# A transformer of four cross-attention and feed-forward layers: the two local attentions' first work made in the stage ahead of each, their feed-forward made block by block, and layer 3's first keys made one feed-forward earlier

### What is the reference?

```python
def shift_token(t):
    t1, t2 = jnp.split(t, 2, axis=-1)
    t2 = jnp.pad(t2, ((0, 0), (1, 0), (0, 0)))[:, :-1]
    return jnp.concatenate([t1, t2], axis=-1)

def _layer(x, wqkv, qs, ksc, wo, lg, lb, w1, b1, w2, b2):
    h = shift_token(x)
    qkv = h @ wqkv                      # 128 -> 3 x (8 heads x 64)
    q, k, v = jnp.split(qkv, 3, axis=-1)
    ...
    q = l2norm(q) * qs
    k = l2norm(k) * ksc
    q, k = rotary_xpos(q, k)
    o = local_attention(q, k, v)        # window 64: own window and the one before
    ...
    x = x + o @ wo
    h = shift_token(x)
    h = (h - mu) / jnp.sqrt(var + 1e-05) * lg + lb
    h = h @ w1 + b1
    a, g = jnp.split(h, 2, axis=-1)     # 341 each
    h = a * jax.nn.gelu(g, approximate=False)
    x = x + h @ w2 + b2
    return x

for l in range(DEPTH):                  # DEPTH = 2
    x = _layer(x, ...)
```

### What does the change do?

- The norm that opens the local transformer is made in the wide attention: batch b-1's statistics at step 6 of batch b, its scaling at step 8; only the last batch's come behind the last output. The block for it is gone.
- A new class, `FirstLocal`, holds the local attention's weights and rotation tables and makes its first work: shift and turns of the first four tiles, batch 0's projections, squares, rotation and normalisation. For layer 0 this stands in the wide attention's last batch, for layer 1 in the feed-forward of layer 0 (blocks 2 and 3). The local attention begins with the turns of batch 0's finished queries and keys and batch 1's projections; the other twelve tiles' shift and turns come behind the first scores.
- The feed-forward runs block by block: moments, scaling, turns, hidden products and outputs of neighbouring blocks are interleaved, the outputs are made with tokens on partitions, so that no turning back is needed, and the last sum is added block by block in layer 1.
- Layer 3's first keys are made in layer 0's feed-forward, and moved by DMA in layer 1's local attention. Its split parts have a buffer for each batch. Layer 3's attention uses buffers of the first pairs for its turned probabilities and outputs.

```diff
+class FirstLocal:
+    SHIFT, TURN, QK, V = 0, 1, 2, 2 + 2 * TPB
+    JOBS = V + TPB
...
+    def sum_squares(self, dve, j):
+        m, NH = self.m, self.NH
+        dve.wait_ge(*m.local_squared.after(j + 1))
+        dve.tensor_reduce(self.ss[:, j, :], self.sq[:, j].rearrange("p (h e) -> p h e", e=self.HD), AX.X, ALU.add).then_inc(m.local_summed.sem, 1)
+        dve.wait_ge(*m.local_summed.after(j + 1))
+        dve.tensor_scalar(self.ssc[:, j * 2 * NH:(j + 1) * 2 * NH], self.ss[:, j, :], 1e-24, None, ALU.max).then_inc(m.local_squares_ready.sem, 1)
+    def rotate(self, dve, j, empty):
+        m, NH, HD = self.m, self.NH, self.HD
+        dve.wait_ge(*m.local_tables.after(6))
+        dve.wait_ge(*empty(self.QK + 2 * j + 1))
+        dve.tensor_tensor(self.own[:, j], self.qk[:, j], self.ta[:, :, j, :].unsqueeze(2).to_broadcast([P, 2, NH, HD]), ALU.mult)\
+            .then_inc(m.local_rotated.sem, 1)
+        for w in range(2):
+            for hf in range(2):
+                to, of = slice(32 * hf, 32 * hf + 32), slice(32 - 32 * hf, 64 - 32 * hf)
+                dve.tensor_tensor(self.other[:, j, w, :, to], self.qk[:, j, w, :, of], self.tb[:, w, j, to].unsqueeze(1).to_broadcast([P, NH, 32]),
+                                  ALU.mult).then_inc(m.local_rotated.sem, 1)
+    def normalise(self, dve, j):
+        m, NH = self.m, self.NH
+        flat = lambda t: t[:, j].rearrange("p w h e -> p (w h e)")
+        dve.wait_ge(*m.local_rotated.after(5 * (j + 1)))
+        dve.tensor_tensor(flat(self.own), flat(self.own), flat(self.other), ALU.add).then_inc(m.local_added.sem, 1)
+        dve.wait_ge(*m.local_added.after(j + 1))
+        dve.wait_ge(*m.local_powers.after(j + 1))
+        heads = self.own[:, j].rearrange("p w h e -> p (w h) e")
+        dve.tensor_tensor(heads, heads, self.rn[:, j * 2 * NH:(j + 1) * 2 * NH].unsqueeze(2).to_broadcast([P, 2 * NH, self.HD]),
+                          ALU.mult).then_inc(m.local_normed.sem, 1)
...
+    for_local = {2: [0], 4: [1], 5: [2, 3], 7: [4, 5], 9: [6], 11: [7]}
...
+        if b + 1 == B:
+            jobs += [(LOCAL, b, n) for n in for_local.get(s, ())]
...
+                        out_power(b - 2)
                 split_inv(B - 2)
+                out_power(B - 2)
+                for j in range(TPB):
+                    local.power(pool, j)
                 split_inv(B - 1)
+                out_power(B - 1)
...
+                def out_moments(b):
+                    dve.wait_ge(*empty((OUT, b, 0)))
...
+                        dve.bn_aggr(out_mv[:, t, :], out_st[:, t, :]).then_inc(m.out_moments.sem, 1)
...
+                def out_scale(b):
+                    dve.wait_ge(*m.out_rstd.after(b + 1))
+                    for t in range(TPB * b, TPB * (b + 1)):
+                        dve.tensor_scalar(y[:, t, :], x[:, t, :], out_mv[:, t, 0:1], out_rs[:, t:t + 1], ALU.subtract, ALU.mult)\
+                            .then_inc(m.out_normed.sem, 1)
+                def prepare_local(s):
+                    if s == 1:
+                        dve.wait_ge(*m.out_normed.after(2 * TPB))
+                        local.copy_half(dve)
+                        local.tables(dve)
+                    if s in (7, 9):
+                        local.sum_squares(dve, s // 2 - 3)
+                    if s in (8, 10):
+                        local.rotate(dve, s // 2 - 4, empty_local)
+                    if s in (11, 13):
+                        local.normalise(dve, s // 2 - 5)
...
+                        if s == 6 and b > 0:
+                            out_moments(b - 1)
+                        if s == 8 and b > 0:
+                            out_scale(b - 1)
                         if s == 8 and b + 1 < B:
                             convert_mask(b + 1)
+                        if b + 1 == B:
+                            prepare_local(s)
                         if s == 10 and b + 2 < B:
...
                 for job in behind:
                     drain(job)
+                out_moments(B - 1)
+                out_scale(B - 1)
...
-    AHEAD_OF_LOOP = [(0, f) for f in range(LAST)] + [(1, f) for f in range(QK, TURN)]
+    local = m.local
+    REST = NT - 2 * TPB
+    SHIFTS, TURNS = 2, REST // 4
+    AHEAD_OF_LOOP = [(0, f) for f in range(TURN, V)] + [(1, f) for f in range(QK, TURN)]
...
-                for b in range(2):
-                    at = lambda f: prepared(b, f)
-                    for j in range(TPB):
-                        sum_squares(b, j)
-                        own_part(b, j, at)
-                        if b == 0:
-                            other_half(dve, j, 1)
-                        if (b, j) != (1, 1):
-                            normalise(b, j)
...
+                dve.wait_ge(*m.zeroed.after(10))
                 maxima(0, 0, 0)
+                for j in range(TPB):
+                    sum_squares(1, j)
+                    own_part(1, j, lambda f: prepared(1, f))
+                    if j == 0:
+                        normalise(1, 0)
...
-                for f in range(TURN, LAST):
+                for f in range(TURN, V):
                     pe.wait_ge(*ring.empty(*prepared(0, f)))
                 scores(0, 0, 0)
-                pe.wait_ge(*m.ready_made.after(8))
+                for w in range(SHIFTS):
+                    at, tiles = shifted(w), of_rest(w)
+                    pe.wait_ge(*ring.free(*at))
+                    out = ring.bank(*at[1:])[:, 0:REST // 2 * D // 2].rearrange("p (t e) -> p t e", e=D // 2)
+                    pe.matmul(out, k["shift"], x[:, tiles, D // 2:D], start=True, stop=False)
+                    pe.matmul(out[:, 1:REST // 2:2, :], k["last"], x[:, tiles.start:tiles.stop:2, D // 2:D], start=False, stop=True)\
+                        .then_inc(ring.fills(*at[1:]), 1)
+                pe.wait_ge(*m.unshifted.after(1))
+                for w in range(SHIFTS):
+                    pe.wait_ge(*ring.empty(*shifted(w)))
+                for f in range(TURNS):
+                    at = turned(f)
+                    pe.wait_ge(*ring.free(*at))
+                    for j in range(4):
+                        ins = pe.transpose(ring.bank(*at[1:])[:, j * P:(j + 1) * P], hb[:, 2 * TPB + 4 * f + j, :], k["ident"])
+                    ins.then_inc(ring.fills(*at[1:]), 1)
+                pe.wait_ge(*m.loaded.after(16))
...
-def gelu_ffn(m, layer):
+def gelu_ffn(m, layer, total=None):
...
-    keys = m.first_keys if layer == 1 else None
+    keys = m.first_keys if layer == 0 else None
     if keys:
         keys.takes(d["L3_xattn_wk"], d["L3_xattn_bk"], d["time_bias"])
+    local = m.local if layer == 0 else None
...
+        behind = {(2, 0): [0], (2, 1): [1], (2, 2): [2, 3], (3, 0): [4, 5], (3, 1): [6], (3, 2): [7]} if local else {}
...
+                def product(i, c):
...
+                    dve.wait_ge(*full(n))
+                    dve.scalar_tensor_tensor(out=prod[0:r, c, cols(i)], in0=bank(n)[0:r, :], scalar=b1[0:r, 0, c:c + 1], in1=gate[0:r, c, :],
+                                             op0=ALU.add, op1=ALU.mult).then_inc(drains(n), 1)
...
+                for i in range(2):
+                    moments(i)
+                    scale(i)
+                dve.wait_ge(*m.loaded.after(16 * (3 + 2 * NC)))
+                for i in range(NB):
+                    product(i, 0)
+                    if i + 2 < NB:
+                        moments(i + 2)
+                    if local and i == 3:
+                        local.sum_squares(dve, 0)
+                    product(i, 1)
+                    if i + 2 < NB:
+                        scale(i + 2)
+                    if local and i == 3:
+                        local.rotate(dve, 0, empty_local)
+                        local.sum_squares(dve, 1)
+                    product(i, 2)
+                    if i == 0:
+                        dve.wait_ge(*m.bias_loaded.after(16))
+                    add_bias(i)
+                    if i > 0:
+                        add_output(i - 1)
+                    if local and i == 1:
+                        dve.wait_ge(*m.x_updated.after(1))
+                        local.copy_half(dve)
+                        local.tables(dve)
+                if local:
+                    local.rotate(dve, 1, empty_local)
+                    local.normalise(dve, 0)
+                add_output(NB - 1)
+                if local:
+                    local.normalise(dve, 1)
...
+                for i in range(NB):
+                    gelu(i, 0)
+                    drain_local(i, 0)
+                    gelu(i, 1)
+                    drain_local(i, 1)
+                    if i + 1 < NB:
+                        copy_turned(i + 1)
+                    gelu(i, 2)
+                    drain_local(i, 2)
+                    if keys and i == 0:
+                        keys.scalar(act, [t[:] for t in y_ps])
...
+                        pe.wait_ge(*m.qk_loaded.after(16 * NC))
                         if keys:
```

(97 more changed lines are left out.)

481 lines of the change are left out of this document (298 added, 183 removed).

### Where does the old version spend its time?

How to read it: one execution, slowest core, us unless ns; L and a number is a source line. 1 busy time by engine, 2 the same in 40 slices (tenths; PEclk the granted TensorE clock), 3 DMA queues, 4 the chain that set the end, 5 groups by cost and what they waited for, 6 DMA issues and landing times. The chain is left out here.

```text
span 1979.6 us, 32889 instructions
## 1 busy us (share of the span) xinstructions
PE 1629.2 (82%) x10815; PEld 861.7 (44%) x10865; DVE 1264.4 (64%) x3353; ACT 1081.4 (55%) x2324; POOL 546.7 (28%) x613
## 2 busy tenths in 40 slices
PE   6769999964699999999998479977699686999933
PEld 4422333322455555555555246643466532333311
DVE  5447676746666656656667478843688546777756
ACT  3404666658455555555554268843588442766724
POOL 0326645110100000000000378711688234333000
PEclk9877999987799999999999689999799985999966
DMA  5224333010100000000000000000000022222000
GB/s 148 41 62 106 65 75 66 18 55 0 34 1 6 6 6 1 6 6 1 1 1 1 23 1 0 0 12 23 1 1 0 24 36 65 43 52 44 11 11 22
DMA packets 60187, 53.28 MB, mean 27 GB/s; under 512 B 9818, under 2 KB 52750, under 8 KB 59926
## 3 DMA queue, kind: packets, MB, share of 16 engines
q1 hardware_dynamic: 59190, 51.17, 11.3%
q10 hardware_dynamic: 864, 0.39, 0.1%
HBM read 30.44 MB, written 1.05 MB: 16 GB/s over the span
## 5 line engine op out<-in xcount | busy, mean ns | idle before, releaser
L1469 DVE CUSTOM_DVE_ANT_0 minus_s_l2x<-s_ps_l2x,mask_b_l2x 128x512 f32<-128x512 f32 x256 | 166.7, 689 | 193.9 <-PE s_ps_l2x L1639 193.8
L1552 ACT ACTIVATE probs_l2x<-minus_s_l2x,nmax_l2x 128x512 f32<-128x512 f32 x256 | 182.7, 715 | 184.3 <-DVE nmax_l2x L1469 184.3
L1026 DVE CUSTOM_DVE_ANT_0 junk_l1x<-s_ps_l1x,mask_b_l1x 128x512 f32<-128x512 f32 x256 | 166.4, 688 | 78.4 <-PE s_ps_l1x L1212 77.0
L1029 DVE TENSOR_REDUCE nmax_l3x<-s_ps_l3x 128x1 f32<-128x512 f32 x256 | 163.3, 685 | 55.7 <-PE s_ps_l3x L1212 53.9
L1078 ACT ACTIVATE pT_l1x<-st_ps_l1x 128x1024 f32<-128x1024 f32 x128 | 131.1, 1024 | 72.8 <-PE st_ps_l1x L1198 72.3
L1512 DVE COPY pT_l2x<-t_ps_l2x 128x512 f32<-128x512 f32 x256 | 164.3, 683 | 1.0 <-PE t_ps_l2x L1648 1.0
L1648 PEld LDWEIGHTS t_ps_l2x<-consts,probs_l2x 128*128 128x128 f32 x1024 | 109.6, 141 | 96.9 <-issue 88.3
L1078 ACT ACTIVATE pT_l3x<-st_ps_l3x 128x1024 f32<-128x1024 f32 x128 | 130.1, 1022 | 33.8 <-PE st_ps_l3x L1198 32.2
L1648 PE MATMUL t_ps_l2x<-consts,probs_l2x 128*128 128x128 f32 x1024 | 139.8, 280 | 0.2 <-ACT probs_l2x L1552 0.2
L2083 POOL TENSOR_TENSOR rn_l2a<-ssc_l2a,consts 128x16 f32<-128x16 f32 x32 | 123.7, 3866 | 47.3 <-DVE ssc_l2a L2123 46.2
L2285 ACT ACTIVATE probs_l2a<-minus_s_l2a,nmax_l2a 128x128 f32<-128x128 f32 (+1 forms) x256 | 105.8, 417 | 17.0 <-DVE nmax_l2a L2186 15.6
(11 more groups left out here) (480 smaller groups left out, 3565.7 us busy)
## 6 DMA issues: line engine op xcount, KB each, us to landing
kT_l1x_first<-parts_l1x_first SPq DMA_DIRECT2D x72, 64.0 KB
kT_l3x_first<-parts_l3x_first SPq DMA_DIRECT2D x72, 64.0 KB
mask_i_l1x<-in_mask SPq DMA_DIRECT2D x8, 512.0 KB, 3.8
maskT_i_l1x<-in_mask_t SPq DMA_DIRECT2D x8, 512.0 KB, 4.7
q_l1x<-parts_l1x_first SPq DMA_DIRECT2D x90, 32.0 KB
q_l3x<-parts_l3x_first SPq DMA_DIRECT2D x90, 32.0 KB
ctxT_l0x<-in_ctxT SPq DMA_DIRECT2D x9, 256.0 KB, 3.2
rows_l0x<-in_ctx SPq DMA_DIRECT2D x9, 256.0 KB, 4.1
```

The lines of the kernel that those rows point to most:

```text
L1026: dve.tensor_tensor_reduce(out=junk[w][:], in0=s_ps[w][:], in1=mask_b[b % 2][:, j, :], scale=-1.0, scalar=3e38, op0=ALU.add, op1=ALU.min, ...
L1029: dve.tensor_reduce(to, s_ps[w][:], AX.X, ALU.max, negate=True).then_inc(m.s_drained[w].sem, 1)
L1469: dve.tensor_tensor_reduce(out=minus_s[n % 4][:], in0=s_ps[n % 2][:], in1=mask_b[b % 2][:], scale=-1.0, scalar=3e38, op0=ALU.add, op1=ALU. ...
L1552: act.activation(probs[n % 4][:], minus_s[n % 4][:], ACT.Exp, bias=nmax[:, b % 2, n:n + 1], scale=-1.0, accum_out=sums[:, b % 2, j, h:h + ...
```

### What were the times without the change?

| what | us |
|---|---|
| median of three executions | 1982.62 |
| the profiled execution: its time / its span | 1981.71 / 1979.6 |
| mean granted TensorE clock | 0.913 |
| layer 2's wide attention | about 515.6 to 1093.7 |
| norm of the local transformer | 1093.7 to 1103.9 |
| local attention, layer 0: start, first loop product of values, end | 1103.87, 1158.4, 1313.6 |
| its feed-forward | 1313.89 to 1366.1 |
| local attention, layer 1 | 1366.16 to 1573.3 |
| its feed-forward and the sum | 1573.63 to 1634.3 |
| VectorE's idle time ahead of the wide attention's 256 maxima (L1469), all for scores | 193.9 |
| GpSimd's power of one tile's norms (L2083), mean of 32 | 3.866 |
| busy share: TensorE, VectorE, ScalarE, GpSimd | 82%, 64%, 55%, 28% |

### Faster or slower?

The kernel now needs 3.2% less time.

The kernel after the change takes 1917.76 us, the median of four executions (1914.89 to 1919.11), against 1980.44 us (1977.85 to 1982.69) of the kernel before, run beside it. The ratio is 0.9682, with a 95% interval of 0.9662 to 0.9702: 3.2% faster, 62.7 us. The prediction was 1922 us, range 1904 to 1942. The profiled execution took 1919.11 us, its span is 1917.3 us and the mean granted clock 0.923 (before 0.913).

What follows compares the result with a forecast made beforehand. The prediction took stage handovers, where work runs one engine after the other, as what the change acts on. Its terms, 7 + 29 + 26 + 13 - 6 - 8 = 61 us saved, gave 1922 us, range 1904 to 1942.

Steps and rivals of the forecast that it cites:

- norm beside the wide attention: Separate norm of 10.2 us goes; only batch 7's tiles, about 3, come behind the last output: saves 7 us.
- first attention's head: First local attention, start to second maxima: 49.8 us before, 21 in the new order, as batch 0 arrives finished: saves 29.
- second attention's head: Second local attention, start to second maxima: 47.1 us before (1366.16 to 1413.22): saves 26.
- layer 1's feed-forward and the sum: Layer 1's feed-forward takes 48 us against 60.7, which hold the keys and the final sum: saves 13.
- wide attention takes work on: Wide attention takes on some 27 us of VectorE, 7 of ScalarE, 5.5 of TensorE; most hides: costs 8.
- layer 0's feed-forward takes work on: Layer 0's feed-forward takes on keys, batch 0's projections and some VectorE rotation: 58 us against 52.3, costs 6.
- a chain of 21 us: New attention head: turns and projections 8 us, first scores, squares, GpSimd power of 3.9, normalise, squares again; 21 in all.
- A block of 8.7 us on TensorE: Feed-forward block from gated matmuls, 6 x 0.87 + 4 x 0.22 + 12 x 0.22 = 8.7 us; four take 35.
- 193.9 us of VectorE's idle time: In the wide attention VectorE idles 193.9 us for scores, so most of the added work hides; 8 us charged.
- The forecast's 58 us: Layer 0's feed-forward: 58 us against 52.3, with keys (3.5) and batch 0's projections (6.6) on TensorE.
- The alternative that the forecast named: Work put into wide attention and layer 0's feed-forward delays them beyond its own length, 40 and 35 us: 1990; slower 0.02.

### Why was the prediction right, and where it was right by balance only?

**The main cause.** The kernel became 62.7 us faster mainly because the two local attentions no longer begin with a long chain that runs one engine after another. In the kernel before, TensorE was busy 23 of the 50 us between the first attention's start and its second maxima; now it is busy 15 of 17.5. The heads went from 49.8 and 47.1 us to 17.5 and 19.7, and with them the granted clock in those stretches rose from 0.71 and 0.74 of full speed to 1.00 and 0.88. The attentions as a whole gave 33.3 and 28.8 us, and their two hosts, the wide attention's last batch and layer 0's feed-forward, took 10.3 us each of that. Undone one at a time on the chip, the parts are worth: batch 0's work laid beside another stage 18.3 us; the norm in it 6.4 more; the block-wise order of layer 1's feed-forward, the sum with it, 10.9; the keys made one feed-forward earlier 9.9; twelve tiles' turns behind the first scores 6.8. These are not to be added up, as they lean on each other: in whole passes the stage was only 5.6 us longer for the keys (60.7 against 55.1), block by block it is 11.7 (54.9 against 43.2).

**The forecast** was 1922 us from a sum of -61; measured were 1917.8 us, and -62.3 in the spans. Some 2 of the 4 us between the two times are the kernel before, which took 1982.6 us when the forecast was made and 1980.4 beside the kernel after. Term by term:

| term | forecast | measured |
|---|---|---|
| norm beside the wide attention | -7 | -6.5 |
| first attention's head | -29 | -32.3 |
| second attention's head | -26 | -27.4 |
| layer 1's feed-forward and the sum | -13 | -17.5 |
| wide attention takes work on | +8 | +10.3 |
| layer 0's feed-forward takes work on | +6 | +10.3 |
| ahead of all this, behind it, and the attentions behind their heads | 0 | +0.8 |

**The norm: right.** It was read that only the last batch's two tiles would come behind the last output. The tail together with the norm fell by 6.5 us, and with the norm put back in a block of its own a kernel took 6.4 us more.

**The heads: right in mechanism, 4.7 us too small in size.** The forecast built the new head as a chain of 21 us: 8 for batch 1's turns and projections, the rest for the first scores, squares, GpSimd's power, normalise and squares. The chain is there: VectorE's second maxima stand behind just this work. From the first scores to the second maxima it took 12.2 us in both attentions, where 13 were forecast. The turns and projections took 5.3 us in the first and 7.5 in the second, and their granted clock differed:

```profile
1110.41:1115.71 5.30, 5.30 (x24) 3.11 (x24) 2.72 (x3) 4.17 (x7) 4.61 (x13) 1.00 0.17 49
1349.68:1357.21 7.53, 7.53 (x24) 5.06 (x24) 2.73 (x3) 4.50 (x7) 4.61 (x13) 0.70 0.28 68
```

TensorE had stood 3.29 us ahead of the first stretch and 6.21 ahead of the second. What the forecast did not say is that part of the gain needs no overlap. With batch 0's work in a block directly ahead of each attention, block and attention together still were 8.0 and 7.3 us shorter than the attention before. About 7 us of those 15.3 are the twelve tiles standing behind the first scores, since the two attentions lost 7.3 with them ahead of the scores. The rest fits two changes that the traces show and no run isolated: the rotation made by VectorE alone, where it had waited 3.5 us for GpSimd's half, and the first maxima made ahead of batch 1's sums, where TensorE had waited 10.5 us for them.

**Layer 1's feed-forward: right in its core, 4.5 us too small at the edges.** A block of 8.7 us on TensorE, four of them 35, was forecast from the gated matmuls, and TensorE took 34.5 us from the first hidden product to the last output. Ahead of it came 6.9 us where 9 were forecast, and 1.9 behind it where 4 were. In whole passes, without keys, the stage took 55.1 us against 43.2, so of the 17.5 us that it gave, 11.9 are the order with the sum, and 5.6 the keys' leaving. Other kernels with the same feed-forward took 44.4 to 44.6 us, so about 1.3 of the 4.5 us may be chance. One dependence was missed: with the keys in the same stage, the short feed-forward stood 9.07 us at its end for the DMAs that move them, because this stage did not end before SyncE had issued the last one, 0.66 us each; and the next stage's first projection came 3.3 us later, after a wait for a bias issued behind them. The keys' move thus saves time in the stage they left, not only costs in the one they entered.

**The wide attention's cost: the right kind, 2.3 us too small.** The forecast read 193.9 us of VectorE's idle time in that attention and let most of the work hide in it. That idle time is spread over eight batches, and batch 0's work stands in the last alone. There TensorE was busy 53.4 of 56.2 us, the work adds 6.6 us to it and 14.1 to VectorE, and the batch grew by 10.3; which of the two engines' work sets that, no run isolated. The seven others took the norm at no cost, 509.4 us against 509.3.

**Layer 0's feed-forward: 6 forecast, 10.3 measured, the largest miss among the costs.** Without batch 0's work, but with the keys, the block-wise stage took 45.1 us, so it pays 17.5 for that work and is 10.3 over the kernel before only because the block-wise order, even with the keys, saves 7.2. The forecast's 58 us are 48 for the blocks, 3.5 for the keys and 6.6 for the projections on TensorE: the rotation of VectorE that it names has no share in them, and the engines share freely. They did not: the copy and six small tables of layer 1's rotation took 6.5 us on VectorE instead of 1.2, because GpSimd was splitting the keys of layer 3 at that time. TensorE's timeline shows what this did, a wait of 3.99 us ahead of the turns of batch 0's tiles, ended by VectorE's product that stood behind the tables:

```profile
1320.67 1.11 PE L1379 MATMUL ring_l2f<-consts,hb_l2a_first 128*128 128x128 f32 x4 [3.99 <-DVE prod_l2f L2735]
```

These turns and the work behind them up to batch 0's first projection, 16 instructions, then took 5.7 us at a granted clock of 0.75; with the keys out of the stage they took 4.3 at 1.00:

```profile
1320.67:1326.41 5.74, 5.74 (x16) 3.40 (x17) 2.05 (x3) 2.66 (x4) 5.24 (x5) 0.75 0.00 0
```

```profile
1313.39:1317.69 4.30, 4.30 (x17) 2.28 (x16) 2.10 (x3) 2.63 (x5) 0.00 (x0) 1.00 0.00 0
```

Two kernels show that the collision is the cause of what lies beyond the forecast. With the keys out of this stage, and the tables at the same place, copy and tables took 1.2 us, TensorE's wait was gone and the stage took 55.3; with nothing changed but the tables made one block later, the wait was gone too and the stage took 57.3 us instead of 62.6, which is within the forecast's 58. In all three the stage ends 6.2 us behind TensorE's last output, with VectorE at the last of the rotation and normalisation, where 4 us were forecast.

The total came out this close by luck of balance: the four savings were sized 8.7 us too small in all (83.7 measured against 75) and the two costs 6.6 us too small (20.6 against 14). The alternative that the forecast named, that each piece put into a host delays it by more than its own length so that the kernel ends at 1990 us, did not happen (its 40 and 35 us would in any case only have cancelled the four savings of 75): the hosts paid about 29 us for what takes 46 in blocks of its own. So of 45.6 us of moved work about two fifths were hidden: with it in its own blocks the kernel lost 18.3 us.

### What carries over to other kernels?

Look at the first 20 to 50 us of each stage by itself: where the window shows no engine busy for much more than half of it and a granted clock of 0.7, as here, look for a chain, and ask whether its first links can be made in the stage ahead. Here that gave 18.3 us, and the changed order and parts within the heads some 15 more, so look at both: which work stands ahead of the first scores without being needed there, and which engine waits for a result that another could have given sooner. Charge the host not by its idle time over the whole stage but by its tightest batch, and by which engines' work will now stand at the same time as VectorE's; a small table that can wait should not stand between GpSimd's instructions and a product that TensorE waits for. After a stage has been shortened, look at what else ends it: here, with the keys in the stage, it was the issue of DMAs that the longer stage had hidden.

### What did the runs show of the hardware that was not expected?

- A VectorE product of two inputs and 64 columns took 0.22 us alone and up to 2.39 us while GpSimd's splits of 1.15 to 1.3 us ran one right behind another; in the kernel with the tables later those that still met a split took 1.18 to 1.32 us. A copy of 256 columns took 1.39 instead of 0.29 us.
- The same code at the end of the wide attention, 58 instructions of TensorE long, took 10.4 us at a granted clock of 1.00, 12.55 at 0.86 and 13.37 at 0.74, in three kernels that do not differ there but for the norm's few instructions. So a difference of up to 3 us between single traces in such a stretch need not be an effect of an edit.
- DMA issues by SyncE took 0.66 us each (12 in 7.92 us): with the keys moved in layer 1's short feed-forward, VectorE stood 9.07 us at its end until the last of them was out.
